# Causal attention with a two-pass softmax: the row maxima are computed ahead of the scores in each half step

## The diff under test

In each half step the calls of `scores` are moved behind the loop over the maximum units. The instructions, buffers and semaphores are the same.

```diff
                     for half in range(2):
-                        for h in (2 * half, 2 * half + 1):
-                            scores(n, b, h)
                         units = PLAN.get(2 * (step0(n) + b) + half, ())
                         spare = len(units) * 1160 + 50 - half_time(n, b, half, before or (n, b))
                         for _ in units:
                             max_unit(n_max, i_max, max(1, spare // (len(units) * 215)))
                             i_max += 1
                             if i_max == len(max_units(n_max % NCH)):
                                 n_max, i_max = n_max + 1, 0
+                        for h in (2 * half, 2 * half + 1):
+                            scores(n, b, h)
                         if before is not None:
                             pv(*before, half)
```

## The program it belongs to

```python
x = x + layernorm(attention(layernorm(x)))     # T = 4096 tokens, C = 256, 16 heads of 16
x = x + layernorm(mixture(layernorm(x)))       # 8 experts, the best 2 per token, FF = 512

def attention(x):
    q, k, v = (heads(x @ W) for W in (Wq, Wk, Wv))
    attn = einsum('bhqd,bhkd->bhqk', q, k) / sqrt(16)
    attn = attn + slopes[:, None] * (arange(T) - 511)        # a bias per head and key
    probs = softmax(where(causal, attn, -big), axis=-1)
    return einsum('bhqk,bhkd->bhqd', probs, v) @ Wo
```

## Where the time went without the edit

| | |
|---|---|
| time, median of 3 runs | 2275.22 us (2274.51 to 2276.8) |
| profiled execution, its own time | 2275.29 us |
| its span in the trace | 2273.5 us |
| TensorE matmul (PE) busy | 2094.5 us, 92% |
| VectorE (DVE) busy | 1684.2 us, 74% |
| ScalarE (ACT) busy | 1400.3 us, 62% |
| L664 product with V, 8704 matmuls | 678.0 us busy |
| L617 maximum, 3172 matmuls | 561.8 us busy |
| L643 scores, 2260 matmuls | 544.4 us busy |
| L732 reduction on VectorE, 1152 | 1279.1 us busy, 1134 ns each |
| L717 exponential on ScalarE, 2232 | 1135.3 us busy, 564 ns each |

### Its profile

How to read it: one execution, slowest core, us unless ns; L and a number is a source line. 1 busy time by engine, 2 the same in 40 slices (tenths; PEclk the granted TensorE clock), 3 DMA queues, 4 the chain that set the end, 5 groups by cost and what they waited for, 6 DMA issues and landing times. The chain is left out here.

```text
span 2273.5 us, 49501 instructions
## 1 busy us (share of the span) xinstructions
PE 2094.5 (92%) x19050; PEld 1139.6 (50%) x19051; DVE 1684.2 (74%) x2602; ACT 1400.3 (62%) x2765; POOL 204.4 (9%) x262
## 2 busy tenths in 40 slices
PE   8879999999999999999999999999979579999980
PEld 4445444443444444444444344443458468888860
DVE  5367899888898997888988889899328734444437
ACT  3314667778788888778888878888966412221215
POOL 1000000000000000000000000000004711111110
PEclk9978999999999999999999999999989689999995
DMA  7623211214422223321110310000036221111116
GB/s 260 233 86 104 70 51 53 68 43 117 116 78 61 60 69 91 100 77 53 42 42 26 88 47 21 7 7 6 7 124 202 94 78 51 51 46 51 51 42 222
DMA packets 145147, 175.94 MB, mean 77 GB/s; under 512 B 29760, under 2 KB 107088, under 8 KB 144944
## 3 DMA queue, kind: packets, MB, share of 16 engines
q1 hardware_dynamic: 134976, 152.30, 22.3%
q0 software_dynamic: 9984, 20.99, 2.9%
HBM read 81.99 MB, written 92.27 MB: 77 GB/s over the span
## 5 line engine op out<-in xcount | busy, mean ns | idle before, releaser
L732 DVE TENSOR_REDUCE a_part_max<-a_mx_ps 128x2 f32<-128x1024 f32 (+3 forms) x1152 | 1279.1, 1134 | 195.0 <-PE a_mx_ps L586 140.2
L717 ACT ACTIVATE a_p<-a_st_ps 128x512 f32<-128x512 f32 (+3 forms) x2232 | 1135.3, 564 | 372.7 <-PE a_st_ps L586 161.6
L664 PE MATMUL a_ot_ps<-a_p,a_v 128*32 128x256 f32 (+1 forms) x8704 | 678.0, 386 | 18.5 <-ACT a_o L707 18.5
L617 PE MATMUL a_mx_ps<-a_k,a_q 52*128 52x512 f32 (+3 forms) x3172 | 561.8, 398 | 27.9 <-POOL a_v L514 21.8
L643 PE MATMUL a_st_ps<-a_q,a_k 52*128 52x512 f32 (+1 forms) x2260 | 544.4, 470 | 0.1
L643 PEld LDWEIGHTS a_st_ps<-a_q,a_k 52*128 52x128 f32 x2260 | 220.2, 183 | 419.9 <-ACT a_p L717 380.5
L664 PEld LDWEIGHTS a_ot_ps<-a_p,a_v 128*32 128x32 f32 x8704 | 174.7, 108 | 327.6 <-issue 163.9
L617 PEld LDWEIGHTS a_mx_ps<-a_k,a_q 52*128 52x128 f32 x3172 | 296.7, 190 | 69.3 <-DVE a_part_max L732 29.5
L1373 ACT ACTIVATE e_hidden<-e_gate_ps 128x512 f32<-128x512 f32 x71 | 42.5, 598 | 301.3 <-PE e_hT_ps L1338 293.2
L1406 DVE TENSOR_TENSOR e_hidden<-e_up_ps,e_hidden 128x512 f32<-128x512 f32 x71 | 49.1, 691 | 147.3 <-PE e_up_ps L1316 147.3
L518 POOL DMA_DIRECT2D maxima<-a_max_turned x32 | 23.6, 738 | 1320.8 <-DVE a_max_turned L749 1283.0
(11 more groups left out here) (153 smaller groups left out, 1516.2 us busy)
## 6 DMA issues: line engine op xcount, KB each, us to landing
table_x<-a_zeros SPq DMA_DIRECT2D x37, 1032.0 KB, 6.4
e_xs<-table_x SPq DMA_DIRECT2D x71, 129.0 KB, 2.3
q_parts<-p_parts SPq DMA_DIRECT2D x16, 512.0 KB, 3.6
k_parts<-p_parts SPq DMA_DIRECT2D x16, 512.0 KB, 3.0
a_q<-q_parts SPq DMA_DIRECT2D x64, 128.0 KB
a_k<-k_parts SPq DMA_DIRECT2D x64, 128.0 KB
o_heads<-a_o SPq DMA_DIRECT2D x32, 256.0 KB, 5.4
w<-L_ffn_W SPq DMA_DIRECT2D x16, 512.0 KB, 3.9
```

What stands on the lines that cost most here:

```text
L617: last = nc.tensor.matmul(mx_ps[m % 2][:, a, 0:width], q_sb[n % SLOTS_Q][rows, hp, j * P:(j + 1) * P].bitcast(F32R), k_sb[rows, hp, k0:k0 ...
L664: last = nc.tensor.matmul(ot_ps[32 * h:32 * h + 32, q0:q1], v_sb[:, b, VW * h:VW * h + 32], probs[s % SLOTS_P][:, h, q0:q1], start=(b == 0 ...
L717: nc.scalar.activation(probs[s % SLOTS_P][:, h, q0:CH], scores_bank(s * HPG + h)[:, q0:CH], ACT.Exp).then_inc(probs_ready, 1)
L732: nc.vector.tensor_reduce(part_max[:, :, hp, j, kc], mx_ps[m % 2][:, :, 0:width], AX.X, ALU.max).then_inc(max_reduced, 1)
```

## Measured

Slower: a run takes 4.2% more time than it did.

| | before | after |
|---|---|---|
| median | 2276.01 us (2274.51 to 2283.0, 4 runs) | 2382.81 us (2360.74 to 2396.55, 4 runs) |
| ratio, 95% interval | 1 | 1.0419 (1.0387 to 1.0452) |
| profiled execution, own time / span | 2275.29 / 2273.5 us | 2375.39 / 2372.6 us |
| mean granted clock of TensorE over the span | 0.959 | 0.929 |
| half clock inside the attention stage | none from 350 us on | 11 stretches, 150 us together |

The change costs 107 us by the medians and 99 us in the two profiled executions. All 99 us lie in the attention stage: what follows it takes 599.3 us before and 599.4 us after.

The account below looks back on a forecast made before the run. The prediction took TensorE to set the attention stage's pace, and after the change the loop through ScalarE's exponentials. It summed 2275 + 38 (steps) + 8 (copy waits) = 2321 us and predicted 2320 us, range 2288 to 2350.

Parts of the forecast that it names:

- Nothing else sets that pace: Attention stage, full-width half steps: TensorE runs without a gap, scores 0.34, maximum 0.31 and product 0.57 making 1.22 us.
- The product of half 0, the first of each step, would wait for the last exponential: Non-diagonal attention steps: 2.53 us a step instead of 2.44, over 420 steps 38 us.
- The wait for the copy would grow by 0.31 us for 31 chunks: Start of each chunk: the product waits 0.31 us longer for ScalarE's copy of the previous output, 10 us at most.
- Little in the diagonal steps: Diagonal attention steps: exponentials are narrow there, so little cost was expected; no size given.
- the strongest way to no loss: Attention stage: ScalarE signals early, 0.26 us of room holds, smoother maxima repay the copies, 2275 us; within 0.2% chance 0.09.

## Review

### Why the prediction was wrong

The measured outcome is 4.2% slower, 2276 to 2383 us; forecast were 2320 us with a range of 2288 to 2350 us. The direction and the place (waits for ScalarE) were right, the amount was not. The main cause is the clock: with the maximum moved out from between the scores and the product, TensorE's wait for the output copy at the start of each chunk grew from 0.60 to 1.17 us, and behind 11 of the 27 waits recorded from 350 us on the granted clock fell from 1.00 to 0.50, for 3 to 51 us at a time and 150 us in all. That cost about 65 of the 99 us between the two profiled executions. Two runs show it from both sides: with repeated matmuls put into these waits the changed kernel took 2316 us, 67 us less in spite of more work and with the scores-to-product path at the same 1.57 us; and with the old order and only the copy made later, so that the wait was 1.08 us, the kernel before took 2336 us, 58 us more for 13 us of longer waits. How the clock weighs such a wait is not settled: with the copy's wait filled down to 0.25 us and a shorter one for a bank of scores, 0.22 us, left as it was, 34 us at half clock remained (2331 us), although the waits summed to less than those of the kernel before.

Point by point:

- "Nothing else sets that pace", 1.22 us a half step. This was so in the quiet stretches, at a granted clock of 1.00. But the forecast took that clock for given after the change too and priced every wait at its own length: it put the cost of a falling clock at nothing, without a reason. This is the step that failed, and it measured about 65 us. The waits were few and short, less than 3% of the stage after the change, and each could be followed by a stretch in which a half step took 2.16 us.
- The product of half 0, the first of each step, would wait for the last exponential, 0.09 us a step, 38 us. The mechanism is visible and the term was too large: a step takes 2.47 us instead of 2.44, not 2.53. The forecast carried over the 0.53 us between scores and exponentials. Behind a maximum instead of behind a product the scores come through sooner, and the exponential starts 0.43 us after them. With the pair of exponentials (1.09 us) and the 0.05 us from their end to the product this makes 0.43 + 1.09 + 0.05 = 1.57 us, about the 1.56 us that the order leaves, so that this loop just sets the pace and the step grew by 0.03 us. With the new order in the regular steps alone the kernel lost 14 us (ratio 1.0061) and the clock stayed.
- The wait for the copy would grow by 0.31 us for 31 chunks, 10 us at most. The recorded waits grew by 14.8 us (16.7 to 31.5; 1.2 us of it is one wait more in the list), most of them by 0.57 us each. Of that 0.31 us is the maximum that no longer lies in the wait. The remaining 0.26 us was idle time before as well, in another place: the second score was held back, and the maximum started 0.57 us behind the scores instead of 0.34. Two short pieces of idle time became one long one. The real price of this term was what it did to the clock.
- Little in the diagonal steps. Where the product of half 0 is empty, two places a chunk, the interval grew from a mean of 2.47 to 2.88 us, 21 us in all, because the padded maximum unit moved ahead of the scores and ScalarE got its work a microsecond later. The effects at full clock sum to about 34 us, near the 46 us of the forecast, but by errors that cancel: too much for the regular steps, too little for these places.
- As the strongest way to no loss, 2275 us, the forecast named a room of 0.26 us that holds. The room was used up, and the copies cost more than their length.

The Trainium skill, page "TensorE: Matmul & The Clock Gate", section "HAM oscillation — how this bites in real kernels", tells of a kernel whose TensorE falls back to the low clock when a wait for a DMA separates its blocks of work, and draws that wait at about 3 to 5 us. The trace here agrees in kind and not in length: the wait was one for ScalarE, and at 1.17 us the clock fell behind 11 of 27.

What stays open: why the clock fell behind 11 of the waits and not behind the others, which look alike in the trace, why it fell four times where the long wait was filled, and what ends a stretch at half clock. By the four executions of the changed kernel, with clocks of 0.936, 0.929, 0.922 and 0.918 and spans of 2358.8, 2372.6, 2387.4 and 2393.6 us, this also makes its scatter of 36 us, where the kernel before scatters by 9 us.

### What to carry to other kernels

When TensorE sets the pace, read the granted clock beside every wait of it, and count a wait of about a microsecond not by its length but by the stretch at half clock that may follow. In a reordering look first at the rare places (start of a row of steps, copy of an accumulator), where the work that moves had been filling a wait, and not only at the regular step. If such a wait can't be shortened, put useful work into it, or repeated matmuls where there is none: here added work made the changed kernel 67 us faster, though it stayed 36 us slower than the one in the old order.

### What the runs showed of the hardware that was not expected

- A wait of 1.17 us in a stream that was 96% busy over 100 us (950 to 1050 us) was followed by a granted clock of one half, 11 times out of 27; lengthening the waits alone, from 0.60 to 1.08 us, brought such stretches too. Waits of 0.60 us at the same places were followed by no half clock from 350 us on in the kernel before, but where the long wait was filled with repeated scores the clock fell four times behind waits of no more than 0.4 us. One stretch, behind a wait of 1.16 us, lasted 51 us although TensorE was recorded busy 10.00 of 10 us in most of it.
- The time from the start of a pair of scores to its first exponential depends on what TensorE did before: in the medians of the regular half steps it was 0.53 us behind a product and 0.43 us behind a maximum.
